# VectorE's sums of squares of q and k placed ahead of a tile's way back and of the residual sum, at each head of the attention loop

## The chip, the cores and the metric

The kernel runs on one core of a Trainium2 chip. The metric is the device time of one launch in microseconds, as the median of several runs. One further execution was profiled; every start, duration and wait below is read from it. Engine names: PE is TensorE (PEld its weight loads), DVE VectorE, ACT ScalarE, POOL GpSimd, SP the queue that issues DMAs.

## The reference, cut to what matters

A network of two layers on 8 sequences of 256 tokens of width 512. Layer 0 is a GRU over time and a mixture of eight experts, with a residual sum. Layer 1, in which the change lies, is an attention block and a ternary feed-forward block:

```
x = x + L0_ffn(L0_cond(cond, x))                       # residual sum
xn = rms_norm(x, g_norm) * (1.0 + scale) + shift        # scale and shift per sequence
q, k, v = split(xn @ W_qkv)                             # 16 heads of 32
q, k = rms_norm(q, g_q), rms_norm(k, g_k)               # per head: needs sums of squares of q and k
attn = softmax(q k^T / sqrt(32));  o = attn v
x = x + L1_ffn(o + o @ W_out)
```

## The kernel before, in words

After the GRU and the experts (up to about 1040 us) the attention runs sequence by sequence. One call of `batch(b)` on each engine works through the 16 heads of sequence b, and between the heads it prepares sequence b+1. Each engine's program is written out by hand and runs in that order; engines wait for each other on counting semaphores. Tables such as `SQUARES_AT` and `PROJECT_AT` say at which head h a step of the next sequence stands.

The steps that matter here, with the lines that the profile shows:

- TensorE: `project(b+1, i)` (L1178, twelve matmuls) makes q or k of 128 tokens for i = 0 to 3 and v for i = 4, 5. `scores_t` (L1234) and `values` (L1249) belong to the heads of b. `turn_back(g)` (L1159) transposes a tile of 128 rows (of a later sequence) into a PSUM bank, `project_out` (L1273) is the output projection of sequence b-1, and `stack` (L1196) transposes the finished q and k for the scores of b+1.
- ScalarE: `take_out` (L1489) copies q, k or v out of PSUM. `softmax` is an exponential (L1520) and a rounded copy (L1525). `square_rows` (L1459) sums the squares of a row of x. `root` (L1494) takes the square roots of all 64 sums of q and k of a sequence; the square root and the exponential each need their function table loaded (the rows ACT_TABLE_LOAD). `high_qk` (L1499) rounds normalised q and k, `high_o2` is L1534.
- GpSimd: `squares(b+1, i)` squares q or k (L2097) into one of two buffers, and for even i multiplies by the gain afterwards (L2101); from i = 2 it waits until VectorE has summed buffer i-2. For heads 8 to 15 it makes the low halves of the probabilities (L2106).
- VectorE: `low_p` (L1917) makes the low half of a head's probabilities, which `values` reads, for heads 0 to 7. `sum_squares(b+1, i)` (L1877) sums the squares per head for i = 0 to 3. `adaptive(g)` (L1865, four instructions) takes a turned tile back from PSUM with scale and shift: a tile's way back. `residual(g)` (L1855) adds the experts' rows to x. `invert` (L1881) and `normalise_qk` (L1888) follow the root, `low_qk` (L1895, L1896) the rounding.

Two waits tie these together. `root` waits for the fourth sum of squares:

```
act.wait_ge(ssk_done, 4 * b + 4)
```

and at heads 3 and 6 TensorE may write the PSUM banks of `project_out` only when the tile that lies there has been taken back:

```
if h in OUT_AT and len(turned_in(b)) > 0:
    pe.wait_ge(xnf_done, EARLY + 2 * b + 1 + OUT_AT[h])
```

Where they stand: `SQUARES_AT = {1: (0, 1), 2: (2,), 3: (3,)}`, `ROOT_AT = 3`. `adaptive` stands at heads 2 and 3 for b = 0 to 5, `residual` at heads 1 and 2 for b = 0 to 4.

Of the kernel before, what the change touches and what calls it, by code (L numbers as in the profile page):

```python
# [81 lines left out]
def mixed_net_kernel(nc, hrows, yrows, xtok, xT, condT, wih, whh, bias, wr, wgu, wdn, wemb, avec, gqk, wqkv, wout,  # L82
                     w1f, w2f, w3f, w1T, w2T, w3T, consts, out):
    with ExitStack() as ctx:
# [752 lines left out]
        def quantise(dve, mt, parts=range(3)):  # L837

            for i in parts:
                dve.wait_ge(neg_done, 3 * mt + i + 1)  # L840
                dst = w12[:, mt, i].rearrange("p k h -> p (k h)") if i < 2 else w3q[:, mt, :]
                nc.vector.scalar_tensor_tensor(dst, tl[:, mt % 3, i * D:(i + 1) * D], thr[:, 0, i:i + 1],
                                               neg[:, mt % 2, i * D:(i + 1) * D], ALU.is_gt,
                                               ALU.subtract).then_inc(q_done, 1)
# [38 lines left out]
        def turned_in(b):  # L883

            return range(EARLY + 2 * b, min(EARLY + 2 * b + 2, NG))

        def summed_in(b):

            return range(SUMMED + 2 * b, min(SUMMED + 2 * b + 2, NG))
# [11 lines left out]
        SQUARES_AT = {1: (0, 1), 2: (2,), 3: (3,)}  # L901
# [45 lines left out]
        def heads_of(a):  # L947
            return a.rearrange("p (h d) -> p h d", h=H)
# [10 lines left out]
        def O_bank(q4):  # L959

            return bank[q4 % 2][:, 0:2 * 4 * (DH + 1)].rearrange("p (q h d) -> p q h d", q=2, h=4)

        with nc.Block() as block:
# [672 lines left out]
            def _(dve):  # L1636
# [215 lines left out]
                def residual(g):  # L1852
                    dve.wait_ge(ysum_done, g + 1)
                    dve.wait_ge(xres_in, 16 * NG)
                    V.tensor_tensor(xres[:, g, :], xres[:, g, :], ysum[:, g % 2, :], ALU.add).then_inc(x1_done, 1)  # L1855

                def invert_rows(g):
                    dve.wait_ge(rms_done, g + 1)
                    V.reciprocal(rinv[:, g:g + 1], rms[:, g:g + 1]).then_inc(rinv_done, 1)

                def adaptive(g):
                    b, half = divmod(g, 2)
                    dve.wait_ge(turn_mm, g + 1)
                    for k in range(KT):
                        op = V.tensor_scalar(xnf[:, b, k, half * P:(half + 1) * P], turn_bank(g)[:, k * P:(k + 1) * P],  # L1865
                                             ada[:, 0, k, b:b + 1], ada[:, 1, k, b:b + 1], ALU.mult, ALU.add)
                    op.then_inc(xnf_done, 1)
# [7 lines left out]
                def sum_squares(b, i):  # L1875
                    dve.wait_ge(sqk_done, 4 * b + i + 1)
                    V.tensor_reduce(ssk[:, i, :], heads_of(sqk[:, i % 2, :]), AX.X, ALU.add).then_inc(ssk_done, 1)  # L1877

                def invert(b):
                    dve.wait_ge(rmsk_done, b + 1)  # L1880
                    V.reciprocal(rk[:, :, :], rmsk[:, :, :]).then_inc(rk_done, 1)  # L1881
                    dve.wait_ge(rk_done, b + 1)

                def normalise_qk(b, i):
                    if i % 2 == 0:

                        dve.wait_ge(q_gain, 2 * b + i // 2 + 1)
                    V.scalar_tensor_tensor(heads_of(qkr[:, i, :]), heads_of(qkr[:, i, :]), SX,  # L1888
                                           rk[:, i, :].unsqueeze(2).broadcast_to((P, H, DH)), ALU.mult,
                                           ALU.mult).then_inc(qk_unit, 1)  # L1890

                def low_qk(b, i):
                    lo, again = (1, 2) if i % 2 == 0 else (2, 1)
                    dve.wait_ge(qk_hi, 4 * b + i + 1)
                    V.tensor_copy(stk[:, i, :, again * DH:(again + 1) * DH], stk[:, i, :, 0:DH])  # L1895
                    V.tensor_tensor(stk[:, i, :, lo * DH:(lo + 1) * DH], heads_of(qkr[:, i, :]), stk[:, i, :, 0:DH],  # L1896
                                    ALU.subtract).then_inc(qk_lo, 1)

                def stack(b, g):
                    dve.wait_ge(qs_mm, 4 * b + g + 1)  # L1900
                    V.tensor_copy(qs[0:96, 4 * g:4 * g + 4, :].rearrange("p h s -> p (h s)"),
                                  bank[5].bitcast(F16)[0:96, :]).then_inc(qs_done, 1)

                def maximum(b, h):
                    dve.wait_ge(s_mm, H * b + h + 1)
                    V.tensor_reduce(mxs[:, :, h], bank[4 + 3 * (h % 2)].rearrange("p (q s) -> p q s", q=2), AX.X,
                                    ALU.max).then_inc(max_done, 1)
# [7 lines left out]
                def low_p(b, h):  # L1915
                    dve.wait_ge(ph_done, H * b + h + 1)
                    V.tensor_tensor(pl[:, h % 3].rearrange("p k s -> p (k s)"), pf[:, h % 3, :],  # L1917
                                    ph[:, h % 3].rearrange("p k s -> p (k s)"), ALU.subtract).then_inc(pl_done, 1)

                def normalise(b, q4):  # L1920
                    O = O_bank(q4)
                    dve.wait_ge(av_head, H * b + 4 * q4 + 4)
                    V.reciprocal(rc[:, :, :], O[:, :, :, DH]).then_inc(rc_done, 1)
                    dve.wait_ge(rc_done, 4 * b + q4 + 1)
                    V.tensor_tensor(of[:, :, 4 * q4:4 * q4 + 4, :], O[:, :, :, 0:DH],
                                    rc[:, :, :].unsqueeze(3).broadcast_to((P, 2, 4, DH)), ALU.mult).then_inc(o_done, 1)

                def low_out(b, q4):
                    dve.wait_ge(oTh_done, 4 * b + q4 + 1)
                    V.tensor_tensor(oTp[:, b % 2, 1, q4, :], bank[q4 % 2][:, 0:S], oTp[:, b % 2, 0, q4, :],  # L1930
                                    ALU.subtract).then_inc(oTl_done, 1)

                def low_o2(b, jp):
                    dve.wait_ge(o2_hi, 2 * b + jp + 1)
                    V.scalar_tensor_tensor(o2p_of(b, 1, jp), out_bank(b, jp), 1 / SW, o2p_of(b, 0, jp), ALU.mult,
                                           ALU.subtract).then_inc(o2_lo, 1)
# [8 lines left out]
                def batch(b, last, more):  # L1945
                    low_p(b, 0)
                    for h in range(H):
                        if h + 1 < (H if last else POOL_LOW):
                            low_p(b, h + 1)
                        if last and h in (4, 9):  # L1950
                            quantise(dve, h // 5)
                        if h % 4 == 0 and h > 0:
                            normalise(b, h // 4 - 1)
                        if 2 <= h < 2 + len(turned_in(b)):
                            adaptive(turned_in(b)[h - 2])
                        if 0 < h <= len(summed_in(b)):
                            residual(summed_in(b)[h - 1])
                        if not last:
                            for i in SQUARES_AT.get(h, ()):
                                sum_squares(b + 1, i)  # L1960
                            if h == ROOT_AT:
                                invert(b + 1)
                                for g in summed_in(b):
                                    invert_rows(g)
                            for i in NORM_AT.get(h, ()):
                                normalise_qk(b + 1, i)
                            for n in LOW_AT.get(h, ()):
                                low_qk(b + 1, n)
                        if b > 0:
                            for jp in O2_AT.get(h, ()):  # L1970
                                low_o2(b - 1, jp)
                        if not last:
                            for g in STACK_AT.get(h, ()):
                                stack(b + 1, g)
                            for i in MAX_AT.get(h, ()):
                                maximum(b + 1, i)
                        if h % 4 == 1 and h > 4:
                            low_out(b, h // 4 - 1)
                    normalise(b, 3)
                    if not last:  # L1980
                        low_v(b + 1)
                    low_out(b, 3)
                    if last:
                        hidden(0)
                        hidden(1)
                        for jp in range(2):
                            low_o2(b, jp)
# [221 lines left out]
```

## Time and profile before

| | |
|---|---|
| median of 3 runs | 1696.36 us (1693.38 to 1698.99) |
| the profiled execution | 1703.78 us, its span 1702.0 us |
| busy over the span | PE 91%, PEld 71%, DVE 70%, ACT 53%, POOL 36% |
| mean granted TensorE clock | 0.924 of full speed |
| attention loop | from about 1093 us to 1478 us in the profile |

The span is the time from the first to the last instruction. A busy share over the whole span mixes stages: in the attention loop no engine is busy all the time, and what a step there is worth is read from which wait ends last at its place.

### The profile page before, as it was taken

Reading aid. Unit: us, or ns where it says so; the run is one execution under the profiler, and the core shown is the slowest. Engines: PE = TensorE matmul, PEld = TensorE weight load, DVE = VectorE, ACT = ScalarE, POOL = GpSimd, SP = SyncE. Lnnn points to the kernel's source line nnn. Section 1 sums busy time; section 2 is a strip of 40 time slices with the busy share of each in tenths; the row PEclk is TensorE's granted clock in tenths of the full one; section 3 lists DMA queues with packets and bytes.
Section 4 is the critical chain, followed back from the end, with each engine's and each line's share of the span. In section 5 each row is a group of like instructions: output and inputs, shape, how many; then the busy total and the mean of one; then the engine's idle time right before and its main releaser. Section 6 shows DMA issues by size and latency. Waiting matters only on the chain.

```text
span 1702.0 us, 76385 instructions
## 1 busy us (share of the span) xinstructions
PE 1552.9 (91%) x31935; PEld 1208.4 (71%) x31935; DVE 1187.9 (70%) x4289; ACT 900.0 (53%) x3329; POOL 609.9 (36%) x1819
## 2 busy tenths in 40 slices
PE   7999999999999999999759996778889888999999
PEld 6999999999999999999736553346556655544444
DVE  6778778787877778888865443677777777672231
ACT  6555555455555556655615444477777777531230
POOL 0333333333333333333625544344445443560000
PEclk9999999999999999955569997789999998999999
DMA  4110110101110011110435734000000010220001
GB/s 182 51 28 11 43 30 21 45 11 56 42 41 12 8 47 46 48 29 29 137 131 165 251 126 160 26 1 26 27 1 2 2 57 2 75 76 31 19 1 50
DMA packets 45735, 91.28 MB, mean 54 GB/s; under 512 B 6608, under 2 KB 25168, under 8 KB 45392
## 3 DMA queue, kind: packets, MB, share of 16 engines
q1 hardware_dynamic: 39152, 65.94, 12.0%
q0 software_dynamic: 6240, 20.45, 3.5%
q8 instruction: 254, 4.16, 1.0%
q14 instruction: 89, 0.73, 0.1%
HBM read 67.69 MB, written 18.61 MB: 51 GB/s over the span
## 4 chain that ended last, share of the span: by engine, by line
PE 29%; DVE 7%; ACT 7%; issue 3%; POOL 2%; DMA 1%; another core or an unknown queue 1%; SPq 0%; ACTq 0%; POOLq 0%; DVEq 0%
PE bank L1292 9%; PE bank L1178 5%; PE bank L1370 4%; PE bank L1102 3%; PE bank L1124 2%; ACT arena L1520 2%; POOL arena L2106 2%; ACT arena L1525 2%; PE bank L1196 1%; DVE arena L1917 1%; PE bank L1091 1%; PE bank L1249 1%; PE bank L1234 1%; PE bank L1273 1%
## 5 line engine op out<-in xcount | busy, mean ns | idle before, releaser
L412 PE MATMUL bank<-arena 128*128 128x8 f16 x12288 | 501.4, 170 | 9.2 <-issue 4.4
L415 PE MATMUL bank<-arena 128*128 128x16 f16 x12288 | 498.3, 182 | 3.4 <-issue 2.2
L412 PEld LDWEIGHTS bank<-arena 128*128 128x128 f16 x12288 | 412.7, 97 | 36.6 <-ACT bank L509 19.3
L415 PEld LDWEIGHTS bank<-arena 128*128 128x128 f16 x12288 | 412.8, 97 | 6.6 <-issue 5.0
L676 POOL TENSOR_TENSOR arena<-arena 128x16 f32<-128x16 f32 x512 | 116.8, 228 | 534.4 <-DVE arena L619 519.7
L479 ACT ACTIVATE arena<-arena 128x16 f32<-128x16 f32 x512 | 114.6, 224 | 308.6 <-DVE arena L598 308.3
L609 DVE TENSOR_TENSOR_SCAN arena<-arena,bank 128x64 f32<-128x64 f32 x512 | 146.8, 287 | 20.3 <-PE bank L415 3.1
L598 DVE TENSOR_REDUCE arena<-bank 128x16 f32<-128x48 f32 x512 | 100.2, 196 | 84.0 <-PE bank L415 78.7
L1292 PE MATMUL bank<-arena 128*128 128x512 f16 x704 | 153.6, 379 | 0.0
L385 PE MATMUL bank<-arena 128*128 128x256 f16 x1008 | 148.3, 273 | 2.6 <-issue 2.6
L1178 PE MATMUL bank<-arena 128*128 128x512 f16 x576 | 137.0, 389 | 4.0 <-DVE arena L1872 3.8
L615 DVE TENSOR_TENSOR_SCAN arena<-arena 128x48 f16<-128x48 f32 x512 | 134.1, 262 | 5.6 <-ACT arena L489 0.2
L489 ACT ACTIVATE arena<-arena 128x16 f32<-128x16 f32 x512 | 119.2, 233 | 24.1 <-DVE arena L609 6.1
L485 ACT ACTIVATE arena<-arena 128x16 f32<-128x16 f32 x512 | 110.3, 215 | 36.2 <-DVE arena L603 3.3
L1292 PEld LDWEIGHTS bank<-arena 128*128 128x128 f16 x704 | 68.9, 98 | 81.2
L603 DVE TENSOR_REDUCE arena<-bank 128x16 f32<-128x48 f32 x512 | 106.1, 207 | 27.1 <-PE bank L415 2.4
L2106 POOL TENSOR_TENSOR arena<-arena 128x512 f16<-128x512 f32 x56 | 67.7, 1210 | 147.3 <-ACT arena L1525 147.2
L677 POOL COPY arena<-arena 128x16 f32<-128x16 f32 x512 | 118.3, 231 | 0.0
L619 DVE TENSOR_TENSOR_SCAN arena<-arena 128x48 f32<-128x48 f32 x512 | 117.2, 229 | 0.4
L624 DVE TENSOR_TENSOR arena<-arena 128x16 f16<-128x16 f32 x512 | 95.8, 187 | 17.7
L1178 PEld LDWEIGHTS bank<-arena 128*128 128x128 f16 x576 | 56.8, 99 | 66.1 <-issue 5.6
L678 POOL COPY arena<-arena 128x16 f32<-128x16 f32 x512 | 102.6, 200 | 0.0
(209 smaller groups left out, 2676.8 us busy)
## 6 DMA issues: line engine op xcount, KB each, us to landing
arena<-yrows SPq DMA_DIRECT2D x16, 512.0 KB, 4.2
arena<-in_wgu SPq DMA_DIRECT2D x48, 128.0 KB
arena<-in_wdn SPq DMA_DIRECT2D x8, 512.0 KB
hrows<-arena SPq DMA_DIRECT2D x16, 256.0 KB, 4.5
arena<-in_xtok SPq DMA_DIRECT2D x16, 256.0 KB
out_y<-arena SPq DMA_DIRECT2D x16, 256.0 KB, 2.0
arena<-in_wih SPq DMA_DIRECT2D x4, 768.0 KB, 7.5
arena<-in_whh SPq DMA_DIRECT2D x4, 768.0 KB, 11.5
```

The costliest lines, as they stand in the source:

```text
L385: mm = nc.tensor.matmul(bank[7][:, half_of(mt)], wihs[:, wp, k, mt, :], xs[:, xp, k, half_of(c)], start=(i % 24 == 0), stop=(i % 12 == 11) ...
L412: mm = nc.tensor.matmul(dst[:, j * B:(j + 1) * B, 1], w, h[:, 0], start=home not in opened, stop=False, skip_group_check=True)
L415: mm = nc.tensor.matmul(dst[:, j * B:(j + 1) * B, 1:3], w, h.rearrange("p a c -> p c a"), start=home not in opened, stop=False, skip_group ...
L479: A.activation(fn[:, HALF[g], 3], rzp[:, 0, HALF[g]], ACT.Sigmoid, scale=1 / SWX).then_inc(r_act[g], 1)
L489: A.activation(inh[:, HALF[g], 0], sn[:, HALF[g], 3], ACT.Tanh, scale=1 / SWX).then_inc(n_act[g], 1)
L609: V.tensor_tensor_scan(flat(sn[:, HALF[g]]), flat(fn[:, HALF[g]]), flat(gate_sums(t, 2, g)), 0.0, ALU.mult, ALU.add).then_inc(n_pre[g], 1)
L615: V.tensor_tensor_scan(flat(mv[:, t % 2, 0, HALF[g]]), flat(fh[:, HALF[g]]), flat(inh[:, HALF[g]]), 0.0, ALU.mult, ALU.add).then_inc(h_hi[ ...
L619: V.tensor_tensor_scan(flat(sh[:, HALF[g]]), flat(fh[:, HALF[g]]), flat(inh[:, HALF[g]]), 0.0, ALU.mult, ALU.add).then_inc(h_f32[g], 1)
L676: G.tensor_tensor(inh[:, HALF[g], 1], zeros[:, :], sh[:, HALF[g], 2], ALU.subtract)
L677: G.tensor_copy(inh[:, HALF[g], 2], sh[:, HALF[g], 2])
L1178: mm = nc.tensor.matmul(bank[5 + i % 2][:, :], xn[:, x_, k, half * P:(half + 1) * P], wqs[:, w_, k, col:col + D], start=(n == 0), stop=(n ...
L1292: mm = nc.tensor.matmul(up_bank(a, u), w12[:, mt, a, k, :], o2p[:, 2 * c:2 * c + 2, part, k, :], start=(part == 0 and k == 0), stop=(part ...
```

## The change

VectorE's loop body is written in another order: at each head, `sum_squares` now stands ahead of `adaptive` and `residual`. Nothing else is changed; the instructions are the same ones.

```
                         if h % 4 == 0 and h > 0:
                             normalise(b, h // 4 - 1)
+                        if not last:
+                            for i in SQUARES_AT.get(h, ()):
+                                sum_squares(b + 1, i)
                         if 2 <= h < 2 + len(turned_in(b)):
                             adaptive(turned_in(b)[h - 2])
                         if 0 < h <= len(summed_in(b)):
                             residual(summed_in(b)[h - 1])
                         if not last:
-                            for i in SQUARES_AT.get(h, ()):
-                                sum_squares(b + 1, i)
                             if h == ROOT_AT:
                                 invert(b + 1)
```

VectorE's order at heads 0 to 3 of the first sequence, from the three `low_p` to `invert`, before (a row is line, operation, result and operands, shape, and a count where it repeats; sequences 1 to 4 have the same piece):

```order
L1917 TENSOR_TENSOR arena<-arena 128x512 x3
L1855 TENSOR_TENSOR arena<-arena 128x512
L1877 TENSOR_REDUCE arena<-arena 128x16 x2
L1917 TENSOR_TENSOR arena<-arena 128x512
L1865 TENSOR_SCALAR arena<-bank,ada 128x128 x4
L1855 TENSOR_TENSOR arena<-arena 128x512
L1877 TENSOR_REDUCE arena<-arena 128x16
L1917 TENSOR_TENSOR arena<-arena 128x512
L1865 TENSOR_SCALAR arena<-bank,ada 128x128 x4
L1877 TENSOR_REDUCE arena<-arena 128x16
L1881 RECIPROCAL arena<-arena 128x64
```

And the same place now:

```order
L1917 TENSOR_TENSOR arena<-arena 128x512 x3
L1877 TENSOR_REDUCE arena<-arena 128x16 x2
L1855 TENSOR_TENSOR arena<-arena 128x512
L1917 TENSOR_TENSOR arena<-arena 128x512
L1877 TENSOR_REDUCE arena<-arena 128x16
L1865 TENSOR_SCALAR arena<-bank,ada 128x128 x4
L1855 TENSOR_TENSOR arena<-arena 128x512
L1917 TENSOR_TENSOR arena<-arena 128x512
L1877 TENSOR_REDUCE arena<-arena 128x16
L1865 TENSOR_SCALAR arena<-bank,ada 128x128 x4
L1881 RECIPROCAL arena<-arena 128x64
```

Sums 0 and 1 have moved ahead of the first residual sum, sum 2 ahead of the first tile's way back and the second residual sum, and sum 3 ahead of the second tile's way back. In the sixth sequence (b = 5) there are no residual sums, so that only the tiles' ways back are passed. Before, from the three `low_p`:

```order
L1917 TENSOR_TENSOR arena<-arena 128x512 x3
L1877 TENSOR_REDUCE arena<-arena 128x16 x2
L1917 TENSOR_TENSOR arena<-arena 128x512
L1865 TENSOR_SCALAR arena<-bank,ada 128x128 x4
L1877 TENSOR_REDUCE arena<-arena 128x16
L1917 TENSOR_TENSOR arena<-arena 128x512
L1865 TENSOR_SCALAR arena<-bank,ada 128x128 x4
L1877 TENSOR_REDUCE arena<-arena 128x16
```

And now:

```order
L1917 TENSOR_TENSOR arena<-arena 128x512 x3
L1877 TENSOR_REDUCE arena<-arena 128x16 x2
L1917 TENSOR_TENSOR arena<-arena 128x512
L1877 TENSOR_REDUCE arena<-arena 128x16
L1865 TENSOR_SCALAR arena<-bank,ada 128x128 x4
L1917 TENSOR_TENSOR arena<-arena 128x512
L1877 TENSOR_REDUCE arena<-arena 128x16
L1865 TENSOR_SCALAR arena<-bank,ada 128x128 x4
```

Each of the last two sums stands one step earlier, and each tile's way back one sum later. In the seventh and eighth sequences nothing moves, and the other engines' orders are the same.

## Rows read from the trace of the kernel before

**Rows 1.** Chain of work that ended last, 1090 to 1148 us: start, us, what.

```profile
1113.58 0.60 DVE arena L1877
```

**Rows 2.** The line L1494: what ScalarE sat idle for before it, us and times.

```profile
  DVE arena L1877: 8.6, 7
```

**Rows 3.** Timeline of ScalarE, first root and third sequence; brackets: idle before, releaser.

```profile
1067.50 0.35 ACT L1494 ACTIVATE arena<-arena,epsb 128x64 f32<-128x64 f32 x1 [3.73 <-DVE arena L1877]
...
1211.52 0.61 ACT L1459 ACTIVATE arena<-arena 128x512 f32<-128x512 f32 x1
...
1212.24 1.28 ACT L1494 ACT_TABLE_LOAD   x1
1214.24 0.35 ACT L1494 ACTIVATE arena<-arena,epsb 128x64 f32<-128x64 f32 x1 [0.72 <-DVE arena L1877]
...
1214.98 1.28 ACT L1520 ACT_TABLE_LOAD   x1
1216.27 0.60 ACT L1520 ACTIVATE arena<-bank 128x512 f32<-128x512 f32 x1
```

**Rows 4.** Timeline of VectorE, the same place in the third sequence.

```profile
1204.40 1.52 DVE L1855 TENSOR_TENSOR arena<-arena 128x512 f32<-128x512 f32 x1
...
1207.48 0.76 DVE L1917 TENSOR_TENSOR arena<-arena 128x512 f16<-128x512 f32 x1 [0.37 <-ACT arena L1525]
1208.17 1.36 DVE L1865 TENSOR_SCALAR arena<-bank,ada 128x128 f32<-128x128 f32 x4
1209.45 0.68 DVE L1855 TENSOR_TENSOR arena<-arena 128x512 f32<-128x512 f32 x1
1210.05 0.67 DVE L1877 TENSOR_REDUCE arena<-arena 128x16 f32<-128x512 f32 x1
1211.64 0.69 DVE L1917 TENSOR_TENSOR arena<-arena 128x512 f16<-128x512 f32 x1 [0.92 <-ACT arena L1525]
1212.25 1.36 DVE L1865 TENSOR_SCALAR arena<-bank,ada 128x128 f32<-128x128 f32 x4
1213.53 0.68 DVE L1877 TENSOR_REDUCE arena<-arena 128x16 f32<-128x512 f32 x1
1214.62 0.55 DVE L1881 RECIPROCAL arena<-arena 128x64 f32<-128x64 f32 x1 [0.42 <-ACT arena L1494]
```

**Rows 5.** Timeline of TensorE, the same place.

```profile
1209.59 2.79 PE L1273 MATMUL bank<-arena 128*128 128x256 f16 x24
...
1216.92 0.39 PE L1234 MATMUL bank<-arena 97*128 97x256 f16 x2 [1.14 <-ACT arena L1520]
```

**Rows 6.** Timeline of GpSimd, squares 1, 2 and 3 of the same sequence.

```profile
1203.88 1.49 POOL L2097 TENSOR_TENSOR arena<-arena 128x512 f32<-128x512 f32 x1
...
1206.66 1.04 POOL L2097 TENSOR_TENSOR arena<-arena 128x512 f32<-128x512 f32 x1 [1.29 <-DVE arena L1877]
...
1209.93 1.10 POOL L2097 TENSOR_TENSOR arena<-arena 128x512 f32<-128x512 f32 x1 [0.55 <-ACT arena L1489]
```

**Rows 7.** Timeline of ScalarE, sixth sequence (b = 5).

```profile
1360.95 0.35 ACT L1494 ACTIVATE arena<-arena,epsb 128x64 f32<-128x64 f32 x1 [1.33 <-DVE arena L1877]
...
1363.78 0.58 ACT L1489 ACTIVATE arena<-bank 128x512 f32<-128x512 f32 x1
...
1365.81 0.63 ACT L1499 ACTIVATE arena<-arena 128x512 f16<-128x512 f32 x1 [0.93 <-DVE arena L1888]
```

**Rows 8.** Timeline of TensorE, sixth sequence.

```profile
1363.27 0.39 PE L1234 MATMUL bank<-arena 97*128 97x256 f16 x2 [0.18 <-ACT arena L1520]
```

**Rows 9.** Window table, TensorE: us, PE busy (count), granted clock, DMA share, GB/s.

```profile
1176.00:1184.00 8.00, 6.98 (x101) 0.79 0.01 2
```

**Rows 10.** Timeline of TensorE, stacking transposes of the second and the third sequence.

```profile
1177.02 1.60 PE L1196 MATMUL bank<-id,arena 128*96 128x128 f16 x16 [2.40 <-DVE arena L1896]
1179.20 1.85 PE L1196 MATMUL bank<-id,arena 128*96 128x128 f16 x16
...
1226.57 1.09 PE L1196 MATMUL bank<-id,arena 128*96 128x128 f16 x16 [2.40 <-DVE arena L1896]
```

More of the change, by code:

```diff
@@ L1953, in batch @@
                             normalise(b, h // 4 - 1)
+                        if not last:
+                            for i in SQUARES_AT.get(h, ()):
+                                sum_squares(b + 1, i)
                         if 2 <= h < 2 + len(turned_in(b)):
@@ L1958, in batch @@
                         if not last:
-                            for i in SQUARES_AT.get(h, ()):
-                                sum_squares(b + 1, i)
                             if h == ROOT_AT:
```

## The prediction, made before the changed kernel was run

> **What bounds the kernel now.** I read the chain of waits first. Inside a sequence of the attention loop it runs through no single engine: it passes from ScalarE to VectorE and back, and one of the links is a sum of squares on VectorE [rows 1]. So I asked next for the line of the square root, which is what reads these sums. Before seven of its executions ScalarE sat idle for VectorE's sums, 8.6 us in all [rows 2]; 3.73 us of that lies at the very first root, ahead of the loop, which the change doesn't touch [rows 3]. The six sequences b = 0 to 5 hold the other 4.9 us.
>
> The timeline of the third sequence shows where one such wait comes from. ScalarE's table load for the root ends at 1212.24 + 1.28 = 1213.52, and the root starts at 1214.24, 0.72 later [rows 3]. VectorE has meanwhile done, in this order, the low half of a head (from 1211.64), the tile's way back (from 1212.25) and only then the fourth sum (1213.53 to 1214.21) [rows 4]. The root starts 0.03 after it. After the root, ScalarE loads the exponential's table and goes on with the softmax; TensorE's next scores wait 1.14 for that exponential [rows 5], and 2.40 for the low halves of q and k before it can stack them [rows 10]. So what the root loses is on the path, and nothing later in the sequence has slack against it that I can find.
>
> **The change, part by part.** Nothing is added or removed: 22 sums change place on VectorE (four in each of b = 0 to 4, two in b = 5), no DMA with them.
>
> Sum 3 ahead of the second tile's way back (b = 0 to 5). The way back occupies VectorE from 1212.25 to 1213.53, 1.28 us [rows 4]; the sum comes earlier by that and ends at about 1212.25 + 0.68 = 1212.93. The root can then start when its table is there, at 1213.52. The gain is the smaller of the two, 0.72, in sequences 0 to 4; in b = 5, where ScalarE waits 1.33 [rows 7], it is 1.28. The square of k that sum 3 reads ends at 1209.93 + 1.10 = 1211.03 [rows 6], in time.
>
> The table load itself decides that 0.72 is all. The exponential after its own load starts 1216.27 - 1214.98 = 1.29 after the load began, so a load costs 1.28 and no more here [rows 3]. The Trainium skill (ScalarE: Activation LUTs, section What ACT_TABLE_LOAD costs) says that a switch of tables takes the same 1283 ns and a drain of about 1380 ns behind it. The trace disagrees: by that rule the root could not have started before 1212.24 + 2.66 = 1214.90, and the gain would be nothing.
>
> Sum 2 ahead of the first tile's way back. The way back starts one sum later, by 0.61 to 0.67 [rows 4], and ends at about 1210.1 to 1210.2 instead of 1209.53. Behind it waits TensorE: its output projection starts at 1209.59 without a gap [rows 5], just after the tile's end, so it now stalls about 0.55 to 0.6 there, and the values, the next scores and the projection of k and v behind it slip as much. What hides this is TensorE's idle 1.14 before the scores at 1216.92 [rows 5]; the exponential that ends this idle comes 0.72 earlier, so 0.42 of cover is left, and TensorE gets there 0.54 to 0.59 earlier instead of 0.72. The missing 0.15 meets the idle 2.40 before the stack [rows 10], and ScalarE has another head's exponential to do first; I cost it at nothing. Were that cover gone, each sequence would lose what the stall is above 1.14.
>
> The second residual sum slips by the same sum, from 1209.45 to about 1210.06, and now lies fully on GpSimd's square 3, which starts at 1209.93 and ends at 1211.03 [rows 6]. The trace has this very meeting: the first residual sum takes 1.52 where the second takes 0.68, and ends at 1205.92, 0.55 after square 1 ended at 1205.37 [rows 4, 6]. So the second would end at 1211.58. ScalarE squares its rows at 1211.52 [rows 3], right ahead of the root's table load: 0.06 lost, in five sequences 0.3. Below, it costs nothing; above, if square 3 itself stretches to the 1.49 of square 1, the residual ends at 1211.97 and takes 0.45 each, 2.3 in all. I take 0.3, since square 3 starts on an idle GpSimd and square 1 had met a low half.
>
> The Trainium skill (SBUF — State Buffer, section Who interferes with whom) calls the port pair of VectorE and GpSimd an exclusive lock that the loser waits for in full. The 1.52 agrees; by the rule the second residual sum also ends at about 1211.58.
>
> Sums 0 and 1 ahead of the first residual sum. That sum leaves square 1 and may save its 0.84, but the low half behind it waits 0.37 for ScalarE anyway [rows 4]. Sum 0 comes 1.5 us earlier and shortens the 1.29 that square 2 waits for it [rows 6]; nobody waits for square 2 so early. Nothing, either way. The reciprocal of the root now stands behind the second way back, which ends at about 1214.2; that is still 0.4 ahead of 1214.62 [rows 4].
>
> The sixth sequence has less cover on TensorE: 0.18 [rows 8] against the same stall. The projection then ends some 0.4 late, and ScalarE's copy of it, at 1363.78, can come only about 0.7 earlier instead of 1.28. But ScalarE idles 0.93 soon after, for VectorE [rows 7], and VectorE is ahead by the full 1.28. Between 0.7 and 1.28; I take 1.2, nearest to that idle row.
>
> The sum: 5 x 0.72 = 3.6, less 0.3, plus 1.2: 4.5 us earlier. With the bounds, 3.6 - 2.3 + 0.7 = 2.0 to 4.9. The profiled execution would go from 1703.78 to 1699.3. It is 7.4 above the median of the runs shown, but none of these terms lies outside the loop, so I take the same 4.5 off the median: 1691.9.
>
> **One thing that the sum leaves out** is TensorE's clock. Around the stack of the second sequence the granted clock is 0.79 [rows 9], so a part of the stretch ran at the lower of its two levels (1.2 and 2.4 GHz), and the first two groups of transposes take 1.60 and 1.85; in the third sequence such a group takes 1.09 [rows 10]. That is (1.60 - 1.09) + (1.85 - 1.09) = 1.27 us on the path per sequence, and both stacks have the same 2.40 idle ahead of them. What decides between them I can't read from these rows, and the change shifts the idle stretches. So each sequence may win or lose 1.27.
>
> **The rivals.** (a) The clock improves: two stacks come back to full speed, 4.5 + 2.5 = 7.0, 1689.3. For it: TensorE's idle 1.14 shrinks, and part of it moves 7 us ahead. Against it: the 2.40 stays. (b) The clock worsens at three stacks: 4.5 - 3.8 = 0.7, 1695.7. (c) The lock costs the upper bound at the second residual sum: 2.0 to 2.5, 1694.2. For it is the 1.49 of square 1; against it, the 1.10 of square 3. (d) Slower. Sum 2 now stands ahead of the way back and waits for square 2, so a late square 2 holds the way back and with it the output projection. Square 2 ends at 1207.70 [rows 6], sum 2 wants it at 1208.1. The first residual sum now runs just ahead of square 2, and the low half at 1207.48 meets it too; if each holds GpSimd for its own 0.7, square 2 ends near 1209.0 and the stall on TensorE grows to about 1.7. It decides from 1.14 on: 0.6 over it in five sequences is 3.0 lost, against 1.2 won in the sixth, 1698.2. Against it: a low half that met square 2 before cost it nothing, 1.04 [rows 6]. (e) The change does nothing, since ScalarE is bound by its table switch after all (the rule above): 1696.4; against it is the 1.29.
>
> **How the numbers follow.** The forecast 0.45, with a range of its own of 1690 to 1694; (a) 0.21, (b) 0.09, (c) 0.13, (d) 0.08, (e) 0.04. About 0.3%, 5.1 us, is what a measurement of this kernel can tell from no change; the forecast is 0.27%, just inside it. The runs shown lie 2.6 to 3 us to either side of their median, so about four tenths of the forecast's chance, and most of (a), fall below 1691.3: faster by more than 0.3% 0.42. Slower by more than 0.3% is half of (d) and the tails of (b) and (e): 0.07. Within: 0.51. The range 1687 to 1697 takes in (a), (b), (c), (e) and leaves out the far side of (a), and (d).
>
> **What would show it.** In the changed profile ScalarE's idle for the sums before the root is gone in b = 0 to 5, and the root follows its table load directly. TensorE has a gap of about 0.55 before the output projection in b = 1 to 5 and less than 0.2 before the scores of head 7. The second residual sum takes about 1.5, the first 0.7. The stretch from root to stack keeps its length, so each sequence is shorter by 0.7. The prediction is wrong if the root still waits, if the gap before the output projection exceeds 1.14, if the gain at the root is given back before the stack, or if the clock around the stacks moves more than the root does.

## The result, and the profile after

The changed kernel takes 1689.24 us (median of 22 runs, 1685.75 to 1695.24) against 1695.11 us for the kernel before, run beside it (22 runs, 1688.04 to 1700.99). The ratio is 0.9971 with a 95% interval of 0.9958 to 0.9984: faster, by 2.7 to 7.1 us. On another chip the same code gave 0.9963 (0.9947 to 0.9979). The prediction was 4.5 us.

The spans of the two profiled executions, 1702.0 and 1687.6 us, differ by 14.4 and are not to be compared as they stand. The loop's first transposition of the maxima (L1221, the last step of a sequence's preparation) starts at 1093.14 us before and at 1082.46 after, though no instruction ahead of it was changed; in a second trace of the unchanged kernel it starts at 1078.27. So I compare inside the loop, from the first to the last of the eight L1221. The window table has one row for each kernel: the window, its length, busy time and count of PE, PEld, DVE, ACT and POOL, then granted clock, DMA share and GB/s. Before:

```profile
1093.14:1435.50 342.36, 292.62 (x3142) 200.74 (x3142) 259.50 (x490) 257.02 (x458) 148.23 (x130) 0.94 0.05 18
```

After:

```profile
1082.46:1421.06 338.60, 293.69 (x3141) 198.48 (x3142) 254.95 (x490) 257.09 (x458) 152.12 (x130) 0.94 0.05 18
```

The loop is 3.76 us shorter, at a mean clock that reads 0.94 in both. VectorE is busy 4.5 us less, GpSimd 3.9 us more.

What ScalarE waits for at the line of the root, L1494, answers to [rows 2]:

```profile
  DVE arena L1877: 3.7, 1
```

Only the first root, ahead of the loop, still waits for a sum of squares. All six waits inside the loop are gone. ScalarE's timeline of the third sequence shows the root directly behind its table load, and below it the root of the sixth sequence, which has no idle time before it either [rows 3, 7]:

```profile
1198.65 0.61 ACT L1459 ACTIVATE arena<-arena 128x512 f32<-128x512 f32 x1
...
1199.38 1.28 ACT L1494 ACT_TABLE_LOAD   x1
1200.67 0.35 ACT L1494 ACTIVATE arena<-arena,epsb 128x64 f32<-128x64 f32 x1
...
1201.41 1.28 ACT L1520 ACT_TABLE_LOAD   x1
1202.70 0.60 ACT L1520 ACTIVATE arena<-bank 128x512 f32<-128x512 f32 x1
...
1345.11 0.35 ACT L1494 ACTIVATE arena<-arena,epsb 128x64 f32<-128x64 f32 x1
```

VectorE's timeline of the third sequence answers to [rows 4]:

```profile
1192.55 0.69 DVE L1877 TENSOR_REDUCE arena<-arena 128x16 f32<-128x512 f32 x1 [0.34 <-POOL arena L2098]
1193.15 0.68 DVE L1855 TENSOR_TENSOR arena<-arena 128x512 f32<-128x512 f32 x1
1194.63 0.69 DVE L1917 TENSOR_TENSOR arena<-arena 128x512 f16<-128x512 f32 x1 [0.79 <-ACT arena L1525]
1195.23 0.68 DVE L1877 TENSOR_REDUCE arena<-arena 128x16 f32<-128x512 f32 x1
1195.83 1.36 DVE L1865 TENSOR_SCALAR arena<-bank,ada 128x128 f32<-128x128 f32 x4
1197.11 0.68 DVE L1855 TENSOR_TENSOR arena<-arena 128x512 f32<-128x512 f32 x1
1198.78 0.69 DVE L1917 TENSOR_TENSOR arena<-arena 128x512 f16<-128x512 f32 x1 [0.99 <-ACT arena L1525]
1199.39 0.68 DVE L1877 TENSOR_REDUCE arena<-arena 128x16 f32<-128x512 f32 x1
```

The fourth sum ends at 1200.07, 0.6 before the table is there at 1200.66. Both residual sums take 0.68. GpSimd's squares 2 and 3 answer to [rows 6] (the line has moved by one):

```profile
1193.52 1.22 POOL L2098 TENSOR_TENSOR arena<-arena 128x512 f32<-128x512 f32 x1 [1.00 <-ACT arena L1489]
1197.07 1.62 POOL L2098 TENSOR_TENSOR arena<-arena 128x512 f32<-128x512 f32 x1 [0.62 <-ACT arena L1489]
```

Square 3 meets the second residual sum and takes 1.62 instead of 1.10; it ends at 1198.69, before the fourth sum wants it at 1199.39. TensorE's timeline has the transposition of the maxima, the output projection, the scores of head 7 and the first stack of the third sequence; then the first projection of the fourth, the first stack of the sixth and the first projection of the seventh [rows 5, 10]:

```profile
1182.91 0.29 PE L1221 MATMUL bank<-cst,arena 128*32 128x128 f32 x1
...
1197.25 2.79 PE L1273 MATMUL bank<-arena 128*128 128x256 f16 x24 [0.37 <-DVE arena L1865]
...
1203.35 0.39 PE L1234 MATMUL bank<-arena 97*128 97x256 f16 x2
...
1213.01 1.09 PE L1196 MATMUL bank<-id,arena 128*96 128x128 f16 x16 [2.41 <-DVE arena L1896]
...
1231.16 4.44 PE L1178 MATMUL bank<-arena 128*128 128x512 f16 x12
...
1357.35 1.09 PE L1196 MATMUL bank<-id,arena 128*96 128x128 f16 x16 [1.60 <-DVE arena L1896]
...
1374.59 4.44 PE L1178 MATMUL bank<-arena 128*128 128x512 f16 x12
```

The place of each step is best read from the L1221 ahead of it, which in the third sequence of before stands here:

```profile
1195.78 0.28 PE L1221 MATMUL bank<-cst,arena 128*32 128x128 f32 x1
```

Before, the output projection starts 13.81 us behind it, the root 18.46 and the stack 30.79 [rows 3, 5, 10]. Now they start at 14.34, 17.76 and 30.10. The root is 0.70 earlier, the output projection 0.53 later, and the stack has kept its 12.33 behind the root (12.34 now). The same three numbers are the measure of the experiments; each ratio is to the kernel before, run beside the other on the same chip:

| third sequence (b = 2), us behind L1221 | output projection | root | stack | loop, us | ratio to before |
|---|---|---|---|---|---|
| before | 13.81 | 18.46 | 30.79 | 342.36, again 342.80 | 1 |
| changed | 14.34 | 17.76 | 30.10 | 338.60, again 338.63 | 0.9971, again 0.9963 |
| fourth sum only | 13.80 | 17.76 | 30.08 | 338.39 | 0.9954 |
| first three sums only | 14.33 | 18.46 | 30.80 | 345.44 | 0.9988 |
| changed, tile back last | 15.41 | 17.76 | 30.09 | 338.97 | 0.9961 |
| changed, a row squared early | 14.33 | 17.15 | 29.48 | 333.00 | 0.9937 |
| changed, both rows early | 15.97 | 17.14 | 30.47 | 338.36 | 0.9961 |
| fourth sum only, a row squared early | 13.81 | 17.15 | 29.48 | 338.36 | 0.995 |
| changed, no table switch (b = 1) | 14.33 | none | 28.83 | 332.83 | 0.9905 |

### The profile page after: what moved, and what is told of

It is laid out like the page before. It is cut to its first block, busy times and chain, and to the rows that moved or that the text cites. A ratio compares the mean times of both kernels' runs of the same rounds, so it can differ in the third digit from the quotient of the medians.

```text
span 1687.6 us, 76385 instructions
## 1 busy us (share of the span) xinstructions
PE 1548.0 (92%) x31935; PEld 1203.0 (71%) x31935; DVE 1182.3 (70%) x4289; ACT 901.6 (53%) x3329; POOL 612.8 (36%) x1819
## 4 chain that ended last, share of the span: by engine, by line
PE 32%; ACT 7%; DVE 6%; POOL 3%; issue 3%; DMA 2%; ACTq 0%; SPq 0%; POOLq 0%; DVEq 0%
PE bank L1292 9%; PE bank L1178 5%; PE bank L1370 5%; PE bank L1102 4%; PE bank L1124 2%; POOL arena L2107 2%; ACT arena L1520 2%; ACT arena L1525 1%; PE bank L1196 1%; PE bank L1091 1%; PE bank L1273 1%; PE bank L1249 1%; PE bank L1234 1%; DMA arena<-hrows,arena 1%; DVE arena L1917 1%
```

## The experiments

**The fourth sum alone.** Only at head 3 do the sums come first:

```
-                        if not last:
+                        if not last and h == 3:
                             for i in SQUARES_AT.get(h, ()):
                                 sum_squares(b + 1, i)
```

with the other heads' sums back behind `residual`.

> Only the fourth sum of squares (head 3) stands ahead of the tile's way back; the first three stand where they stood before. Theory (the root's wait for the fourth sum is the whole gain): ScalarE's idle for the sums before the root falls from 8.6 us to the 3.7 us of the first root, TensorE has no gap of 0.37 before the output projection, and the time is that of the changed kernel, about 0.997 of before (4 to 6 us less). Rival (the first three sums bring a part, by an earlier square 2 and by the residual sum leaving square 1): about half the gain, 0.9985 of before.

Measured: 0.9954 (0.9933 to 0.9976). The idle for the sums at L1494 is 3.7 us, the first root's alone. TensorE's timeline of the third sequence has the transposition of the maxima, the output projection without a gap, and the stack:

```profile
1177.65 0.28 PE L1221 MATMUL bank<-cst,arena 128*32 128x128 f32 x1
...
1191.45 2.79 PE L1273 MATMUL bank<-arena 128*128 128x256 f16 x24
...
1207.73 1.09 PE L1196 MATMUL bank<-id,arena 128*96 128x128 f16 x16 [2.40 <-DVE arena L1896]
```

The whole gain is there with one of the four moves; the rival's 0.9985 lies outside the interval.

**The first three sums alone.** The condition is `h < 3` instead of `h == 3`.

> The first three sums stand ahead, the fourth behind the tile's way back as before. Theory: the root still waits 0.72 in sequences 0 to 4 and 1.33 in b = 5, TensorE has the gap of about 0.37 before the output projection and its idle before the scores shrinks from 1.14 by as much, and the time is that of before, 1.000 within 0.002. Rival (the first three sums bring a part): 0.9985. Second rival (the gap on TensorE costs): 1.001, 0.3 us in each of five sequences.

Measured: 0.9988 (0.9973 to 1.0003). The second rival's 1.001 lies outside this interval; it can't tell the other two expectations apart. The trace can. ScalarE's root waits as before:

```profile
1199.22 0.35 ACT L1494 ACTIVATE arena<-arena,epsb 128x64 f32<-128x64 f32 x1 [0.72 <-DVE arena L1877]
```

and on TensorE the gap before the output projection is there, the idle before the scores has shrunk from 1.14 to 0.62, and the stack stands where it did, 30.80 behind the L1221:

```profile
1180.76 0.28 PE L1221 MATMUL bank<-cst,arena 128*32 128x128 f32 x1
...
1195.09 2.79 PE L1273 MATMUL bank<-arena 128*128 128x256 f16 x24 [0.37 <-DVE arena L1865]
...
1201.91 0.39 PE L1234 MATMUL bank<-arena 97*128 97x256 f16 x2 [0.62 <-ACT arena L1520]
...
1211.56 1.10 PE L1196 MATMUL bank<-id,arena 128*96 128x128 f16 x16 [2.40 <-DVE arena L1896]
```

So these moves neither bring nor cost anything at the stack. The loop of this trace is 3 us longer than before's; its second and fourth sequences have first projections at a lowered clock, 4.44 and 4.34 us instead of 2.75.

**The tile's way back later still.** In the changed kernel, `residual` also stands ahead of `adaptive`:

```
+                        if 0 < h <= len(summed_in(b)):
+                            residual(summed_in(b)[h - 1])
                         if 2 <= h < 2 + len(turned_in(b)):
                             adaptive(turned_in(b)[h - 2])
-                        if 0 < h <= len(summed_in(b)):
-                            residual(summed_in(b)[h - 1])
```

> The changed kernel, and at head 2 the residual sum also stands ahead of the tile's way back, so that this ends another 0.6 later in sequences 0 to 4. Theory (the idle of 2.40 ahead of the stack covers TensorE's lateness): the gap before the output projection grows from 0.37 to about 1.0, the root and the stack come as in the changed kernel, and the time is the same, 0.997 of before. Rival (the stall on TensorE is paid once it exceeds the idle before the scores of head 7): the stack is 0.6 later in five sequences, 3 us, 0.9985 of before.

Measured: 0.9961 (0.9947 to 0.9975). The gap grew more than expected, to 1.45, because the residual sum in its new place meets GpSimd's multiplication by the gain (1190.49 to 1192.12) and takes 1.17 instead of 0.68; the tile's way back follows it. VectorE's timeline has the sum:

```profile
1191.51 1.17 DVE L1855 TENSOR_TENSOR arena<-arena 128x512 f32<-128x512 f32 x1
```

TensorE's timeline, with L1221, output projection and stack:

```profile
1178.59 0.28 PE L1221 MATMUL bank<-cst,arena 128*32 128x128 f32 x1
...
1194.00 2.79 PE L1273 MATMUL bank<-arena 128*128 128x256 f16 x24 [1.45 <-DVE arena L1865]
...
1208.68 1.09 PE L1196 MATMUL bank<-id,arena 128*96 128x128 f16 x16 [1.78 <-DVE arena L1896]
```

The stack is at 30.09 as in the changed kernel; its idle went from 2.41 to 1.78. A stall of 1.45 on TensorE costs nothing at the stack, and the rival falls.

**One row squared early.** In the changed kernel, ScalarE does the first `square_rows` ahead of the copy of k at head 2, in an idle stretch:

```
+                            if h == 2 and len(summed_in(b)) > 0:
+                                square_rows(summed_in(b)[0])
                             if h in PROJECT_AT:
                                 take_out(b + 1, PROJECT_AT[h])
-                            if 2 <= h < 2 + len(summed_in(b)):
-                                square_rows(summed_in(b)[h - 2])
+                            if h == 3 and len(summed_in(b)) > 1:
+                                square_rows(summed_in(b)[1])
```

> The changed kernel, and on ScalarE the first squaring of rows at head 2 stands ahead of the copy of k instead of behind it, in an idle stretch of 1.8 us. Theory (after the change the root is bound by ScalarE's own work up to its table load): the root comes another 0.62 earlier in sequences 0 to 4, 3.1 us in all, 0.9985 of the changed kernel and about 0.995 of before. Rival (TensorE's projection and its stall now bound the sequence, since it reaches the scores of head 7 without idle): the root comes earlier but the stack does not, and the time is that of the changed kernel, 0.997 of before.

Measured: 0.9937 (0.9916 to 0.9957), 1679.24 us. ScalarE still idles 1.19 before the copy, and the root follows its table load without a wait; ScalarE's timeline of this kernel, as start and length in us:

```profile
1188.76 0.60 ACT L1489 ACTIVATE arena<-bank 128x512 f32<-128x512 f32 x1 [1.19 <-PE bank L1178]
...
1191.13 1.28 ACT L1494 ACT_TABLE_LOAD   x1
1192.43 0.35 ACT L1494 ACTIVATE arena<-arena,epsb 128x64 f32<-128x64 f32 x1
```

TensorE's timeline of the same sequence in this kernel, with L1221's product, the output projection and the stack:

```profile
1175.28 0.28 PE L1221 MATMUL bank<-cst,arena 128*32 128x128 f32 x1
...
1189.61 2.79 PE L1273 MATMUL bank<-arena 128*128 128x256 f16 x24 [0.37 <-DVE arena L1867]
...
1204.76 1.09 PE L1196 MATMUL bank<-id,arena 128*96 128x128 f16 x16 [2.26 <-DVE arena L1898]
```

The root and, in TensorE's rows, the stack are both 0.61 to 0.62 earlier than in the changed kernel. After the change, then, the root is bound by what ScalarE does up to the table load. This version beats both kernels in the median; against the changed kernel on the same chip (0.9947 to 0.9979) the intervals overlap. The loops of the traces differ by 5.6 us. The earlier roots explain about 2.6 of it: some 0.61 in each of the second to fifth sequences, but only 0.17 in the first, where the stack now stands 13.79 behind the root instead of 13.30. The rest goes with matmuls at another clock, above all the first projection of the seventh sequence (2.75 instead of 4.44).

**Both rows early.** As the last, and `residual` for both tiles at head 1, both `square_rows` at head 2 ahead of the copy.

> As the kernel with the first squaring of rows early, and the second residual sum and the second squaring of rows one head earlier too, so that both squarings fill ScalarE's idle stretch ahead of the copy of k. Theory (the root is bound by ScalarE's work up to its table load, until the fourth sum is next): the root comes 0.57 earlier again in sequences 0 to 4, limited then by the end of the fourth sum; 2.9 us, 0.9983 of that kernel and about 0.992 of before. Rival (the two squarings delay the copy of k and with it square 3 and the fourth sum): the root comes no earlier, 0.994 of before.

Measured: 0.9961 (0.9944 to 0.9979): the step too far, and the most telling of the runs. VectorE first, two residual sums in 2.13 and the low half of a head in 1.75 instead of 0.69:

```profile
1186.58 2.13 DVE L1856 TENSOR_TENSOR arena<-arena 128x512 f32<-128x512 f32 x2
1188.62 1.75 DVE L1918 TENSOR_TENSOR arena<-arena 128x512 f16<-128x512 f32 x1
```

and GpSimd at the same time:

```profile
1186.95 1.21 POOL L2100 TENSOR_TENSOR arena<-arena 128x512 f32<-128x512 f32 x1 [1.01 <-ACT arena L1489]
...
1188.23 1.60 POOL L2104 TENSOR_TENSOR arena<-arena,gg 128x512 f32<-128x512 f32 x1
```

The low half ends at 1190.37, 0.54 after GpSimd's multiplication by the gain (1189.83): it has waited that out in full. ScalarE's copy of k is 13.48 behind the L1221, as with one row, and the root waits again, 0.61, for the fourth sum:

```profile
1189.82 0.60 ACT L1489 ACTIVATE arena<-bank 128x512 f32<-128x512 f32 x1 [0.36 <-PE bank L1178]
...
1193.48 0.35 ACT L1494 ACTIVATE arena<-arena,epsb 128x64 f32<-128x64 f32 x1 [0.61 <-DVE arena L1878]
```

and TensorE waits 2.00 for the tile's way back, with the stack 30.47 behind the L1221:

```profile
1176.34 0.28 PE L1221 MATMUL bank<-cst,arena 128*32 128x128 f32 x1
...
1192.31 2.79 PE L1273 MATMUL bank<-arena 128*128 128x256 f16 x24 [2.00 <-DVE arena L1866]
...
1206.81 1.09 PE L1196 MATMUL bank<-id,arena 128*96 128x128 f16 x16 [1.60 <-DVE arena L1897]
```

Here the root is at 17.14, as early as with one row, but the stack stands 13.33 behind it instead of 12.33. The rival is right that the root comes no earlier, but its 0.994 lies just below the interval, as the theory's 0.992 does, and its reason did not come about: the copy of k was not late. VectorE was, and through it TensorE.

**No table switch.** The changed kernel without the attention block's square roots (of q and k, and of the rows) and without their table loads on ScalarE; VectorE writes constants (`tensor_scalar(rk, ssk, 0.0, 1.0, mult, add)`) where it took reciprocals.

> The changed kernel without the square roots in the attention block: ScalarE takes no root of the sums of squares and loads no table for it, and VectorE writes a constant where it took the reciprocals, so q, k and the rows are scaled by a constant instead of their norms. It prices the table switch that bounds the root after the change. Theory (a load costs its 1.28 and is all on the path): from the end of the fourth sum to the exponential of head 5 each sequence saves two loads and the root, about 3.3 us, of which the idle of 2.40 ahead of the stack lets about 2.5 through; seven sequences, 17 us, 0.990 of the changed kernel and about 0.987 of before. Rival (TensorE's own work is the bound once the root is early): less than 1 us a sequence, 0.993 of before. Second rival (a switch costs twice the load): 5 us a sequence and more, 0.977 of before.

Measured: 0.9905 (0.9877 to 0.9932). In the second sequence ScalarE now idles 2.67 for TensorE's projection:

```profile
1145.38 0.60 ACT L1487 ACTIVATE arena<-bank 128x512 f32<-128x512 f32 x1 [2.67 <-PE bank L1178]
```

and TensorE's timeline puts the stack 28.83 behind its L1221, and 14.50 behind the output projection:

```profile
1125.11 0.28 PE L1221 MATMUL bank<-cst,arena 128*32 128x128 f32 x1
...
1139.44 2.79 PE L1273 MATMUL bank<-arena 128*128 128x256 f16 x24 [0.37 <-DVE arena L1861]
...
1153.94 1.09 PE L1196 MATMUL bank<-id,arena 128*96 128x128 f16 x16 [1.60 <-DVE arena L1892]
```

Taking some 3.3 us of ScalarE's work away moves the stack by 30.10 - 28.83 = 1.27. The theory's 2.5 was too much; the first rival's mechanism is right (TensorE's own work is next), with 1.27 instead of less than 1.

Together with the last experiment this gives two limits for the second to the fifth sequence. At full clock no run has the stack earlier than 12.33 behind the root, or earlier than 14.50 behind the output projection: 15.97 + 14.50 = 30.47 with both rows early, 14.33 + 14.50 = 28.83 without the switch. In the other rows of the table the root's limit is the later one: 15.41 + 14.50 = 29.91 against 17.76 + 12.33 = 30.09 with the tile back last.

**Both kernels once more.** Unedited.

> The changed kernel once more, unedited, to tell what comes with the code from what comes with the execution. Theory: the root follows its table load in all sequences and stands 17.76 us after the turn of the maxima wherever the projections run at full clock; which sequences' stacks and projections run at a lowered clock, and when the loop begins, differs from the first profile. 0.997 of before. Rival (the clock's pattern belongs to the change): the same sequences are slow as in the first profile.

> The kernel before once more, unedited, for a second trace of it. Theory (the clock's pattern inside the loop belongs to the code, since the changed kernel showed the same one twice): the loop takes 342.4 us again, with the stacks of the second and fourth sequence slow. Rival (it belongs to the execution): another pattern, and a loop that differs by more than 1 us.

Measured: the loop of the changed kernel takes 338.63 us, against 338.60 in its first trace, though it begins 8.7 us earlier (1073.72 to 1082.46). The first projection of the fourth sequence is slow in both, 4.44 us:

```profile
1222.43 4.44 PE L1178 MATMUL bank<-arena 128*128 128x512 f16 x12
```

and so is that of the seventh, and the stacks are slow in the same sequences. So the rival holds: as far as two traces show, the clock's pattern belongs to the code. The kernel before gave 342.80 us against 342.36, with the same slow stacks in the second and fourth sequence and one more slow group in each of the fifth and sixth (1.94 instead of 1.09), so its pattern repeats in part. Ahead of the loop it was 14.9 us faster than in its first trace.

**The fourth sum and one row.** The first and the fourth experiment's edits together.

> Only the fourth sum ahead of the tile's way back, and the first squaring of rows early on ScalarE: the two edits that moved the root, without the three sums that did nothing. Theory: the root 0.7 and 0.62 earlier, no gap before the output projection in b = 1 to 4, the time of the kernel with the changed order and the row early, 0.994 of before. Rival (the first three sums matter once the root is earlier, since sum 2 or the residual sum is then late): 0.996 of before.

Measured: 0.995 (0.9932 to 0.9969), an interval that holds both expectations. The trace has the root at 17.15 and the stack at 29.48 in the third sequence, as with the row alone, so the rival's reason fails; but the loop takes 338.36, not 333.00, with slow first projections or stacks in the third to sixth sequences. The same edits to the path, with another order on VectorE, met another pattern of clock.

## Why the prediction was right, and where its steps missed

The time lies in the range of 1687 to 1697, and the mechanism is the one named: the wait of the root for the fourth sum. The median, 1689.24, is below the forecast's own range (1690 to 1694) and falls on rival (a)'s 1689.3 by luck: all of these were taken off the median of three runs, 1696.36, where 22 runs gave 1695.11. By the ratio, 0.9971, the gain is 4.9 us (2.7 to 7.1), nearer the forecast's 4.5 than the 7.0 of (a); the interval alone doesn't exclude (a), but the loops of the traces speak against it: 342.36 and 342.80 us before, 338.60 and 338.63 now. Step by step:

- **The root.** Predicted 0.72 earlier in sequences 0 to 4 and 1.28 in b = 5, limited by the table load. Measured 0.70 at full clock, and 16.59 instead of 17.85 behind the L1221 in b = 5, 1.26. The root follows the load by 1.29 from its start, so a load costs 1.28, as the row of before had it. The Trainium skill's drain of about 1380 ns behind each load (ScalarE: Activation LUTs, What ACT_TABLE_LOAD costs) isn't in these rows, and with it rival (e) falls.
- **The output projection.** Predicted 0.55 to 0.6 late; it starts 0.53 later, of which the timeline counts 0.37 as idle. That this costs nothing at the stack is shown in b = 1 to 4 (the first sequence has no output projection). In b = 5 it does cost: the stack comes 12.24 behind the root instead of 11.96, since 14.33 + 14.50 = 28.83 is there the later limit; with the fourth sum alone it is 11.96. So the sixth sequence gave 0.98, where I took 1.2 within 0.7 to 1.28.
- **The second residual sum was mis-sized.** I took 1.52 for it, ending 0.55 after square 3, and 0.06 lost on ScalarE in five sequences, 0.3. It takes 0.68, and square 3 takes 1.62 in its stead, without harm. The step that failed is the order at the port: I had square 3 first, by 0.13; in the trace it starts 0.03 to 0.04 ahead, in all five sequences, and still loses. The Trainium skill (SBUF — State Buffer, Who interferes with whom) says that the order of issue decides which of the two blocks. The rows show starts and not issue, so they do not settle this; that the loser waits agrees (1.62, and 1.75 for VectorE in the run with both rows early).
- **The point from which (d) decides.** I put it at a stall of 1.14, TensorE's idle before the scores. The runs show that the stack has more room: a stall of 1.45 cost nothing in b = 1 to 4, and one of 2.00 cost 1.0 (b = 1, 2 and 4). By the two limits, the output projection may start at 30.09 - 14.50 = 15.59 behind the L1221, 1.78 later than before. The mechanism of (d) is real, as the run with both rows early shows; the change is far from it.
- **The clock.** I left it out of the sum and gave it two rivals of 1.27 a sequence. In the loop's 3.76 us it works both ways. Up to the root, the fourth sequence gains only 0.10 and the seventh loses 1.68, having a first projection of 4.44 (in the fourth, a wait of 0.92 for a DMA had been there before). Behind the stack, the second, the fourth and the sixth sequence gain 0.72, 0.92 and 0.63, the third loses 0.49. All stretches up to the root make 2.6 us, those from root to stack -0.3, and those behind the stack 1.5. So something of (a) and something of (b) happens, in different sequences. One of the prediction's own signs of being wrong showed too: in the second and the fourth sequence the clock behind the stack moved more than the root did (0.72 and 0.92 against 0.70 and 0.10), though not over the whole loop.

The six roots' 5 x 0.70 + 1.26 = 4.8, less 0.3 in b = 5, is the change's own part at full clock, 4.5. This is what was predicted, but that it fits so closely is luck: 0.3 was taken off for a residual sum that cost nothing, and the roots and b = 5 were put 0.1 and 0.2 too high. What the clock adds or takes in the loop was not forecast; in this pair the 4.5 less the measured 3.76 leaves 0.7 that it took.

## What to carry to other kernels

When an instruction that another engine awaits stands behind ones that nobody awaits yet, the gain from exchanging them is the wait, capped by the waiting engine's own next limit; look that one up first (here the table load, 0.72 of a possible 1.28). A step moved back costs only from the point at which its path overtakes the other one at their meeting place, so measure both paths from a common start. And compare stages rather than spans when the stages ahead scatter by more than the effect.

## What the runs showed of the hardware that was not expected

The granted clock's pattern within the loop went with the code and not with the execution in the two traces of the changed kernel: 338.60 and 338.63 us, with first projections of 4.44 us in the same two sequences. In the kernel before it repeated in part. The clock over the first such projection is 0.57:

```profile
1231.00:1235.00 4.00, 4.00 (x13) 0.57 0.04 6
```

This row is the changed kernel's window table of TensorE. The projection of twelve matmuls takes 2.75 at the full level of 2.4 GHz; part of this stretch ran at 1.2. Edits that put root and stack of the third sequence at the same place (a row squared early, with and without the first three sums moved) gave loops of 333.00 and 338.36 us. Which idle stretch ahead makes the clock fall was not isolated and stays open.

Where a residual sum on VectorE and a square on GpSimd start within 0.04 us, VectorE's kept its 0.68 and GpSimd's took 1.62 instead of 1.04 to 1.10, although its row starts first. It came out so in all five sequences of the changed kernel, in both of its traces.
